# V kept by rows in DRAM, a second set of weight buffers, and another split of the decoding over the stages

### Which function is being tuned?

```python
x = x + layernorm(attention(layernorm(x), Wq, Wk, Wv, Wo))
Wg, Wu, Wd = (NF4[codes] * scales_by_block_of_64 for codes, scales in (gate, up, down))  # 2752 x 1024
h = layernorm(x)
x = x + layernorm((silu(h @ Wg.T) * (h @ Wu.T)) @ Wd.T)
```

### Which lines change?

V is stored as `v_rows`, one DRAM row of 4,160 bytes for each of the 128 rows of a tile, where `v_pairs` had eight pieces of 520 bytes; attention reads a pair of heads as a column range of it. A row tile gets three decoding periods in place of two. The first 48 units (eight groups) are spooled to DRAM, and come back through a ring of 12 buffers. The last 18 units stay in SBUF, in 12 `fresh` buffers: four in `v_in`, three in `pt_pair`, one in `heads_low`, and four that were part of the ring. TensorE takes the groups in the order 0, 1, 8, 2, 3, 9, 4, 5, 6, 7, 10. The gate operations follow at a pace of 1.45 periods in place of 2.1. The diff, cut to its core:

```diff
-SPOOLED = 58
+ORDER = [0, 1, 8, 2, 3, 9, 4, 5, 6, 7, 10]
+SPOOLED_GROUPS = 8
+SPOOLED = SPOOLED_GROUPS * PER_GROUP
-RING = 16
+SLOTS = 16
+RING = 12
+FRESH = 12
-        v_dram = nc.dram_tensor("v_pairs", (HEADS // 2, ST, P, 2 * VW), F16, kind="Internal").ap()
+        v_dram = nc.dram_tensor("v_rows", (ST, P, HEADS * VW), F16, kind="Internal").ap()
...
+        fresh = []
+        def unit_at(n):
+            return ring[:, n % RING] if n < SPOOLED else fresh[(n - SPOOLED) % FRESH]
         def unit_used(eng, n):
             if n >= 0:
                 g, m, _ = unit_place(n)
                 if m < 2:
-                    eng.wait_ge(s_gate_up, 2 * g + 2)
+                    eng.wait_ge(s_gate_up, 2 * ORDER.index(g) + 2)
                 else:
-                    eng.wait_ge(s_down, g + 1)
+                    eng.wait_ge(s_down, ORDER.index(g) + 1)
...
-        PERIODS_PER_ROW = 2
+        PERIODS_PER_ROW = 3
...
             def store_v(i):
                 sp.wait_ge(s_vlo, i + 1)
-                sp.dma_start(v_dram[:, i].rearrange("j p c -> p j c"),
-                             v_out[:, i % 2, :].rearrange("p (j c) -> p j c", c=2 * VW)).then_inc(d_v[i % 2], 16)
+                sp.dma_start(v_dram[i], v_out[:, i % 2, :]).then_inc(d_v[i % 2], 16)
...
             def load_v(pair):
                 need(sp, s_PV, 3 * (2 * pair - 3) + 3)
-                sp.dma_start(v_in[:, pair % 2, :, :], v_dram[pair].rearrange("s p c -> p s c")
+                cols = slice(pair * 2 * VW, (pair + 1) * 2 * VW)
+                sp.dma_start(v_in[:, pair % 2, :, :], v_dram[:, :, cols].rearrange("s p c -> p s c")
                              ).then_inc(d_vin[pair % 2], 16)
...
+        fresh += [v_in[:, :, :, :].rearrange("p a s c -> p (a s c)")[:, j * 2 * UN:(j + 1) * 2 * UN].rearrange(
+            "p (a c) -> p a c", a=2) for j in range(4)]
+        fresh += [pt_pair[:, j, :, :] for j in range(1, PT_RING)]
+        fresh += [heads_low[:, 2, :].rearrange("p (a c) -> p a c", a=2)]
+        fresh += [ring[:, j] for j in range(RING, SLOTS)]
...
-        PACE = 2.1
+        PACE = 1.45
...
-            for g in range(1, NG):
-                early = PER_GROUP * g + 4 <= SPOOLED
+            for p in range(1, NG):
+                early = p < NG - 1
                 if not early:
-                    down(g - 1)
-                gate_up(g)
+                    down(p - 1)
+                gate_up(p)
                 if early:
-                    down(g - 1)
+                    down(p - 1)
```

More of the change, by code:

```diff
@@ L90 @@
 UNITS = NG * PER_GROUP
-SPOOLED = 58
+ORDER = [0, 1, 8, 2, 3, 9, 4, 5, 6, 7, 10]
+SPOOLED_GROUPS = 8
+SPOOLED = SPOOLED_GROUPS * PER_GROUP
+assert sorted(ORDER) == list(range(NG)) and [g for g in ORDER if g < SPOOLED_GROUPS] == list(range(SPOOLED_GROUPS))
 LEFTS = 4
 STAGES = 3
-RING = 16
-FIRST_SLOTS = RING // 2 - 2
+SLOTS = 16
+RING = 12
+FRESH = 12
+FIRST_SLOTS = SLOTS // 2 - 2
 class Count:
@@ L142, in build @@
         hT = hT_all[:, :].rearrange("p (a k s) -> p a k s", a=2, k=KT)
-        ring = hT_all[:, 0:RING * 2 * UN].rearrange("p (r a c) -> p r a c", r=RING, a=2)
-        wo_pair = hT_all[:, RING * UN:RING * UN + 2 * KT * E].rearrange("p (a k n) -> p a k n", a=2, k=KT)
-        assert RING * UN + 2 * KT * E <= 2 * KT * S and RING * 2 * UN <= 2 * KT * S
+        ring = hT_all[:, 0:SLOTS * 2 * UN].rearrange("p (r a c) -> p r a c", r=SLOTS, a=2)
+        wo_pair = hT_all[:, SLOTS * UN:SLOTS * UN + 2 * KT * E].rearrange("p (a k n) -> p a k n", a=2, k=KT)
+        assert SLOTS * UN + 2 * KT * E <= 2 * KT * S and SLOTS * 2 * UN <= 2 * KT * S
         dq = sb("dq", [P, 10 * UN], F32)
@@ L198, in unit_place @@
             return g, j // 2, j % 2
+        fresh = []
+        def unit_at(n):
+            return ring[:, n % RING] if n < SPOOLED else fresh[(n - SPOOLED) % FRESH]
         def target(n):
-            return stage[:, n % STAGES] if n < SPOOLED else ring[:, n % RING]
+            return stage[:, n % STAGES] if n < SPOOLED else unit_at(n)
         def unit_used(eng, n):
@@ L266, in high_part @@
                 need(v, d_spool[n % STAGES], 16 * (n // STAGES))
+            elif n < SPOOLED + FRESH:
+                v.wait_ge(*(s_PV, NY) if n < SPOOLED + 7 else (s_S, NY) if n == SPOOLED + 7 else (s_mm, QT))
             else:
-                unit_used(v, n - RING)
+                unit_used(v, n - FRESH)
             v.tensor_copy(target(n)[:, 0, :], left[:, n % LEFTS, :]).then_inc(s_whi, 1)
@@ L708, in rows_vector @@
                     v.sem_inc(s_fac, 1)
-                for h in periods_of(i)[1:]:
+                for h in periods_of(i)[1:2]:
                     vector_period(v, h, [0, 1])
@@ L712, in rows_vector @@
                     turned_low(i + 2)
-                for h in periods_of(i)[1:]:
+                for h in periods_of(i)[1:2]:
                     vector_period(v, h, [2])
+                for h in periods_of(i)[2:]:
+                    vector_period(v, h)
                 if i == FACTORS_AT + 2:
@@ L1111, in build @@
         o_rows = sb("o_rows", [P, QT, E], F32, c3)
-        wo_raw = ring[:, FIRST_SLOTS:RING // 2].rearrange("p r a c -> p (r a c)").bitcast(F32).rearrange(
+        wo_raw = ring[:, FIRST_SLOTS:SLOTS // 2].rearrange("p r a c -> p (r a c)").bitcast(F32).rearrange(
             "p (u e) -> p u e", e=E)
@@ L1468, in build @@
         inter = pt_pair[:, 0, :, :].rearrange("p a (e c) -> p e a c", e=INTER)
+        fresh += [v_in[:, :, :, :].rearrange("p a s c -> p (a s c)")[:, j * 2 * UN:(j + 1) * 2 * UN].rearrange(
[3 more added lines that the diff above has]
+        fresh += [ring[:, j] for j in range(RING, SLOTS)]
+        assert len(fresh) == FRESH
         y_norm = o_rows
@@ L1485, in build @@
         assert GROUP == INTER * QW and SPOOLED >= RING
-        PACE = 2.1
+        PACE = 1.45
         gated_in, GATED_IN = {}, {}
         for e in range(2 * NG):
-            last_up = PER_GROUP * (e // 2) + 3
-            ready = 2 * last_up + (5 if last_up < SPOOLED else 4)
+            last_up = PER_GROUP * ORDER[e // 2] + 3
+            ready = 2 * last_up + 4 if last_up >= SPOOLED else 0
             gated_in[e] = max(ready, int(PERIOD_F + 1 + PACE * e))
@@ L1496, in build @@
         FINAL = max(LAST_PERIOD, max(GATED_IN)) + 1
-        for n in range(SPOOLED, UNITS):
-            g, m, _ = unit_place(n - RING)
-            assert gated_in[2 * (g if m == 2 else max(g - 1, 0)) + 1] < 2 * n + 3
+        for n in range(SPOOLED + FRESH, UNITS):
+            g, m, _ = unit_place(n - FRESH)
+            assert gated_in[2 * ORDER.index(g) + 1] + (0 if m < 2 else 2) < 2 * n + 3
         LOAD_IN = {}
@@ L1502, in build @@
             g, m, _ = unit_place(n - RING) if n >= RING else (-1, 0, 0)
-            h = PERIOD_F if n < RING else gated_in[2 * g + 1] + (1 if m < 2 else 3)
-            LOAD_IN.setdefault(max(h, 2 * n + 5, PERIOD_F), []).append(n)
+            h = PERIOD_F if n < RING else gated_in[2 * ORDER.index(g) + 1] + (1 if m < 2 else 3)
+            LOAD_IN.setdefault(max(h, PERIOD_F), []).append(n)
         def unit_there(pe, n):
@@ L1531, in feed_tensor, with gate_up @@
         def feed_tensor(pe):
-            def gate_up(g, rows=range(QT)):
+            def gate_up(p, rows=range(QT)):
+                g = ORDER[p]
                 q0, w = rows[0] * P, len(rows) * P
                 for t in range(2):
-                    e = 2 * g + t
+                    e = 2 * p + t
                     need(pe, s_it, e - GP + 1)
@@ L1544, in gate_up @@
                                 mm = pe.matmul(gp[:, e % GP, m * QW + q0:m * QW + q0 + w],
-                                               ring[:, n % RING, a, c0:c0 + P], xnT[:, b, k, q0:q0 + w],
+                                               unit_at(n)[:, a, c0:c0 + P], xnT[:, b, k, q0:q0 + w],
                                                start=(k == 0 and a == b), stop=(k == KT - 1 and a == 1))
@@ L1548, in gate_up, with down @@
                         mm.then_inc(s_gate_up, 1)
-            def down(g):
-                pe.wait_ge(s_ilo, 2 * g + 2)
-                last = g == NG - 1
+            def down(p):
+                g = ORDER[p]
+                pe.wait_ge(s_ilo, 2 * p + 2)
+                last = p == NG - 1
                 by_tile = [(t, q) for t in range(2) for q in range(QT)]
@@ L1560, in down @@
                         for a, b in ((0, 0), (0, 1), (1, 0)):
-                            mm = pe.matmul(yp[:, q, c, :], inter[:, (2 * g + t) % INTER, a, q * P:(q + 1) * P],
-                                           ring[:, n % RING, b, c * CH:(c + 1) * CH],
-                                           start=(g == 0 and t == 0 and a == b), stop=(last and t == 1 and a == 1))
+                            mm = pe.matmul(yp[:, q, c, :], inter[:, (2 * p + t) % INTER, a, q * P:(q + 1) * P],
+                                           unit_at(n)[:, b, c * CH:(c + 1) * CH],
```

(1 more changed line is left out.)

### What did one profiled run look like?

How to read it: one execution, slowest core, us unless ns; L and a number is a source line. 1 busy time by engine, 2 the same in 40 slices (tenths; PEclk the granted TensorE clock), 3 DMA queues, 4 the chain that set the end, 5 groups by cost and what they waited for, 6 DMA issues and landing times.

```text
span 1116.4 us, 13791 instructions; the slowest of 8 cores (1092.6 to 1116.4 us)
## 1 busy us (share of the span) xinstructions
PE 807.1 (72%) x5129; PEld 457.0 (41%) x5129; DVE 638.1 (57%) x866; ACT 680.5 (61%) x789; POOL 463.5 (42%) x337
## 2 busy tenths in 40 slices
PE   1798548564494788767697359878868779786965
PEld 1343223222241433323243135555554756554633
DVE  5635232433341777756886457898856535444574
ACT  2566456473262867767668447787765647656781
POOL 2223122321331567645657636777672322122331
PEclk9898878878697889889888578998979899888988
DMA  8699999999899676898755896788733699999840
GB/s 281 153 170 137 157 134 158 212 132 141 94 93 196 148 158 150 177 205 181 166 137 137 191 280 157 194 200 202 212 105 76 179 285 288 270 276 294 217 87 38
DMA packets 102613, 197.30 MB, mean 177 GB/s; under 512 B 10513, under 2 KB 57361, under 8 KB 102418
## 3 DMA queue, kind: packets, MB, share of 16 engines
q1 hardware_dynamic: 91314, 172.83, 68.5%
q0 software_dynamic: 9504, 17.31, 11.5%
q10 hardware_dynamic: 1728, 6.29, 2.1%
HBM read 163.73 MB, written 49.95 MB: 191 GB/s over the span
## 4 chain that ended last, share of the span: by engine, by line
DMA 28%; issue 19%; DVE 17%; PE 13%; POOL 11%; SPq 6%; ACT 4%; DVEq 0%; POOLq 0%; ACTq 0%
DMA dq<-scaled_scales 19%; POOL stage L273 4%; DMA v_pairs<-v_out 4%; DVE maxima L902 2%; ACT dq L261 2%; POOL rot L1009 2%; DVE dq L289 2%; SPq L220 2%; DVE dq L283 2%; POOL r_pair L1001 2%; DVE rot L1093 2%; DVE maxima L906 2%; PE low_banks L1188 1%; DMA dq<-in_wv 1%; PE high_banks L1216 1%
## 5 line engine op out<-in xcount | busy, mean ns | idle before, releaser
L261 ACT ACTIVATE dq<-dq 128x1024 f32<-128x1024 f32 (+1 forms) x396 | 392.5, 1046 | 122.7 <-DVE dq L279 58.5
L273 POOL TENSOR_TENSOR stage<-dq,stage 128x1024 f16<-128x1024 f32 x58 | 124.5, 2147 | 265.1 <-DVE stage L269 265.1
L739 PE MATMUL high_banks<-wv_pair,hT_all 128*128 128x512 f16 x720 | 176.9, 408 | 58.4 <-DVE v_out L640 58.4
L289 DVE SCALAR_TENSOR_TENSOR dq<-dq 128x1024 f32<-128x1024 f32 x66 | 89.5, 1356 | 168.2 <-DMA dq<-scaled_scales 167.7
L1168 POOL TENSOR_TENSOR pt_pair<-probs,pt_pair 128x1024 f16<-128x1024 f32 x48 | 113.0, 2360 | 74.8 <-ACT probs L1254 57.8
L1544 PE MATMUL high_banks<-heads_low,hT_all 128*128 128x256 f16 (+1 forms) x1152 | 127.7, 276 | 21.0 <-DMA hT_all<-weight_units 12.8
L1024 PE MATMUL low_banks<-hT_all,wt_pair 128*128 128x512 f16 (+1 forms) x552 | 116.2, 377 | 33.1 <-DVE wt_pair L451 24.8
L739 PEld LDWEIGHTS high_banks<-wv_pair,hT_all 128*128 128x128 f16 x720 | 73.5, 104 | 155.7 <-issue 86.6
L1544 PEld LDWEIGHTS high_banks<-heads_low,hT_all 128*128 128x128 f16 x1152 | 110.1, 103 | 39.0 <-DMA hT_all<-weight_units 15.0
L283 DVE SCALAR_TENSOR_TENSOR dq<-dq 128x1024 f32<-128x1024 f32 x66 | 111.4, 1687 | 2.6 <-ACT dq L261 2.4
L1009 POOL TENSOR_TENSOR rot<-rot 128x512 f32<-128x512 f32 (+1 forms) x40 | 61.6, 1541 | 111.2 <-DVE rot L1093 111.2
(11 more groups left out here) (142 smaller groups left out, 1230.4 us busy)
## 6 DMA issues: line engine op xcount, KB each, us to landing
dq<-scaled_scales SPq DMA_DIRECT2D x132, 256.0 KB, 7.8
weight_units<-stage SPq DMA_DIRECT2D x58, 512.0 KB, 10.4
hT_all<-weight_units SPq DMA_DIRECT2D x58, 512.0 KB, 18.8
v_pairs<-v_out SPq DMA_DIRECT2D x16, 520.0 KB, 21.3
v_in<-v_pairs SPq DMA_DIRECT2D x8, 1040.0 KB, 9.6
heads_low<-in_x SPq DMA_DIRECT2D x16, 512.0 KB, 18.3
k_pairs<-r_pair SPq DMA_DIRECT2D x32, 256.0 KB, 4.2
heads_k<-k_pairs SPq DMA_DIRECT2D x64, 128.0 KB, 6.2
```

What stands on the lines that cost most here:

```text
L261: a.activation(to, from_, ACT.Prelu, bias=bias, scale=scale, alpha=slope).then_inc(s_bend, 1)
L273: pool.tensor_tensor(target(n)[:, 1, :], left[:, n % LEFTS, :], target(n)[:, 0, :], ALU.subtract).then_inc(s_wlo, 1)
L289: v.scalar_tensor_tensor(out=left[:, n % LEFTS, :], in0=left[:, n % LEFTS, :], scalar=SHIFT, in1=scale_in[:, n % 2, :], op0=ALU.add, op1=A ...
L739: mm = pe.matmul(vp[:, i % 2, n, :], hT[:, a, k, i * P:(i + 1) * P], wv_pair[:, b, k, n * CH:(n + 1) * CH], start=(k == 0 and a == b), sto ...
```

### How long did it take before?

| what | value |
|---|---|
| median of 3 runs | 1107.35 us (1101.89 to 1109.15) |
| profiled execution, its own time | 1118.19 us |
| its span on the slowest core | 1116.4 us |
| spans of the eight cores | 1092.6 to 1116.4 us |
| granted TensorE clock, mean by core | 0.845 to 0.873 of full speed |
| TensorE matmul busy | 807.1 us (72%) |
| ScalarE busy | 680.5 us (61%) |
| VectorE busy | 638.1 us (57%) |
| GpSimd busy | 463.5 us (42%) |
| DMA | 197.30 MB in 102,613 packets, 57,361 of them under 2 KB |

### Faster or slower?

Faster: a run takes 5.9% less time than it did.

The changed kernel took 1043.31 us (median of 4, 1034.9 to 1056.81) against 1107.03 us before: ratio 0.9406, 95% interval 0.9337 to 0.9474. That is 64 us, where the prediction had 80. The profiled execution took 1034.9 us, with a span of 1033.1 us; it was the shortest of its four, and the profiled execution before (1118.19 us) was longer than each of its timed runs, so the two traces lie 83 us apart. In some executions one die runs at a lower clock and takes longer, and ratios with an interval leave these out, so they can differ a little from the ratio of the medians.

What follows compares the result with a forecast made beforehand. The prediction took full DMA engines to bound the row stage, with ScalarE next, and TensorE to limit feed-forward after the change. 1107 - 38 (row stage) - 42 (feed-forward) = 1027 us, range 995 to 1065.

Steps and rivals of the forecast that it cites:

- The store was dear and on the path: Row stage: a V store costs 7 us of a tile's 18 to 20, as 4 KB rows 2 us.
- the third period in the row stage: Row stage: half a unit more per tile adds 2.6 us of transfers; with quicker stores, net -38 us over 15 tiles.
- The feed-forward stage: End of the kernel: seven units leave, TensorE sets the pace, eleven groups cost at least 193 us; taken as -42 us.
- Attention stays as it is: Attention: it reads V in the same 520-byte pieces, so its time does not change.
- The way to slower that was named: Row stage: repeated scale reads cause the low rate, third period stretches tiles by 4 us: 1125 us; slower by over 1% 0.03.

### Why was the prediction right and where it was wrong?

**The main cause: the V store.** The gain comes from storing V by rows; the rest of the change, taken together, adds nothing to it. With that part alone the kernel took 1013.04 us against 1089.11 us before (0.9319, interval 0.9251 to 0.9387); the whole change on the same chip took 1047.5 us (0.9514, 0.9426 to 0.9602). The other parts together, the third decoding period, the extra buffers and the order of the groups, cost about 2%: in the traces they lose 70 us in the row stage and 8 us in rotation and attention, and gain 54 us at the end.

**The store was dear and on the path: right.** The prediction put a store at 7 us of all DMA engines, and 2 us by rows. The packet records of the trace before give each 520-byte piece a mean of 71 to 126 ns by core, 101 ns over all eight, so 1,024 of them over 16 engines are 4.6 to 8.1 us, 6.5 us in the mean; a store of 128 rows of 4,160 bytes, at 165 to 173 ns each, is 1.3 to 1.4 us. With V by rows alone a row tile fell from 19.7 to 13.2 us on one core and by 6.3 us in the mean of all eight: that difference of 5 us, and a little more. The prediction laid the price to the 520-byte pieces without saying what in them is dear. It is not their number: with as many pieces of 512 bytes the kernel took 0.9408 of before (0.9341 to 0.9474), nearly all of the gain.

**The step that failed: the third period in the row stage.** The prediction priced half a decoded unit more per tile by its bytes, 2.6 us, and by ScalarE's work, 14 us per tile in all, and took 38 us off the row stage (its own terms, 7 us less 2 and 2.6 more, give 2.4 us per tile and 36 us). The stage ended no earlier than before (314 and 317.5 us). On one chip it ended at 250 us with V by rows alone and at 320 us with the whole change. No run has the third period alone, but the buffers, the order of the groups and the pace act in later stages, so it is the third period that put back what V had taken off, and a little more. Neither bytes nor work filled that time: over 175 us of the row stage the DMA share was 0.66, and ScalarE was busy for 114 us. A round of waits took most of it. SyncE issues in order, and it had the scale loads of a tile behind weight loads, which wait until ScalarE has squared the weights of that same tile. The scales then need 8 to 11 us to land, within the tile that wants them, while VectorE and all behind it stand still. With the scale loads issued ahead of the weight loads the row stage ended at 275 us, 45 of the 70 us, and the kernel took 1014.73 us against 1099.99 us. What makes up the other 25 us was not isolated; ScalarE was then busy for 142 of 175 us. The prediction read the limits from busy times and never from the order on the issuing queue, though VectorE's waits for scales, 69 of 175 us on core 0, stood in the trace before.

**The feed-forward stage: right in kind, too small.** Forecast were 42 us less, with TensorE as the limit at 17.5 us per group. On one chip the stretch from the output projection on fell from 267 to 212.5 us, 54 us less, all of it in the feed-forward stage (the output projection took 27 us in both). TensorE was the limit, but a group took 15.66 us: its second part, the product with the down weights, took 5.18 us, where the forecast had 7.05 for each group. That price was that of the slow groups. In the timeline of TensorE before, five second parts took 7.0 to 7.4 us and six took 5.3 us, as in these two:
```profile
1066.28 5.35 PE L1561 MATMUL low_banks<-hT_all,pt_pair 128*128 128x512 f16 x24
1080.29 7.04 PE L1561 MATMUL low_banks<-hT_all,pt_pair 128*128 128x512 f16 x24 [8.66 <-DVE pt_pair L1614]
```
The five slow ones stood behind waits for VectorE of 2.3 us or more. With the gaps gone the stretch had a granted clock of 0.99, where it had 0.91 with V by rows alone.

**Attention stays as it is: right; the rotation was left out.** Rotation and attention together came out 23.5 us shorter (506 to 482.5 us); attention, from its first product with V on, took about 200 us in both, so it is the rotation. V by rows alone shows it too (476 us), but so does the kernel before with only the scale loads issued earlier in the row stage (488 us), where V kept its old pieces. Only the landing of the last store had been thought of; what shortens the rotation was not isolated.

**The sum.** In the traces, on cores 0 to 3: 3.5 us lost in the row stage, 23.5 and 61.5 us gained behind it, 81.5 in all. The profiled executions are 83 us apart and the medians 64, since the one before took 11 us more than its median and the one after 8 us less. That the total came near the forecast is in part luck: a missed gain in the row stage met one that was too small at the end and one that nobody had forecast. The way to slower that was named had a third period stretch each tile by 4 us, if the 520-byte pieces were not to blame. They were to blame, and the third period stretched the tile all the same, by 7.0 us, from 13.2 to 20.2, through the order of issue above all; only the quicker V store hid it. With the old V layout put back into the changed kernel it took 1120.24 us against 1099.99 us.

### What carries over to other kernels?

Price a change part by part: here one part, the layout of V, carried the whole gain and the rest, which was most of the diff, cost 2%. Before work is moved into a stage whose engines look idle, follow one round of its waits through the queue that issues the loads: a load behind another that waits for work of the same tile arrives late, whatever the busy shares say. And look at the size of the pieces in which a store reaches DRAM, and at where they begin: here 520 bytes cost two to four times what 512 did.

### What did the runs show of the hardware?

Written pieces of 520 bytes, laid end to end in DRAM, took 71 to 126 ns in the mean by core in the kernel before, with a median of 28 to 51 ns and a tenth of them above 173 to 319 ns, so it is a long tail that makes them dear. In the changed kernel with the old V layout, where the DMA share was 0.77 to 0.81, the mean was 62 to 87 ns. Pieces of 512 bytes at multiples of 512 took 28 to 31 ns. Read back from DRAM in attention, pieces of 520 bytes took 33 to 42 ns, whether they lay end to end or at a stride of 4,160 bytes. The Trainium skill, "DMA: Bandwidth & Descriptors", section "Specifications", puts the least size for the full rate at 512 bytes; the 520-byte writes lie above it and were slow all the same, and here the measurement decides. The same page of the Trainium skill, section "How a descriptor splits into AXI transactions", says that a piece is split into transactions of 256 bytes which must start at multiples of 256, with one more for what is left over. By that, as an estimate, a 512-byte piece in its place is two transactions and a 520-byte piece three. The order agrees with the runs, but the size of the step does not: the writes took two to four times as long, and the reads hardly longer. No run here tells the size of the pieces from the place where they begin.

TensorE's granted clock in the stretch from the output projection on was 0.91 while it was busy for 212 of 266 us, with gaps, and 0.99 while it was busy for 197 of 213 us. The 24 matmuls of 512 columns in 5.18 us ran at the upper of its two levels (12,288 columns at 2.4 GHz are 5.12 us, at 1.2 GHz 10.24 us); those in 7.04 us ran for a part of the time at the lower one. In the timeline of TensorE before, those stood behind waits of 2.3 to 8.7 us for VectorE, and the quick ones behind 1.2 us or none. The Trainium skill, "TensorE: Matmul & The Clock Gate", section "What's actually happening", has the clock throttled by default and released by activity, and these two stretches agree: the one with fewer gaps had the higher grant. Activity is not all that sets it: in the row stage (core 0) TensorE was busy for 148 of 175 us at a grant of 0.93 with V by rows alone, and for 148 at 0.79 in the changed kernel with the scale loads issued first; why stays open.
